# A Mamba stage on one core: one ScalarE table set for Exp and Ln, the copy of the summed states on ScalarE, and u*D as a diagonal block on TensorE

**Trace summary.** The page is one execution under the profiler, slowest core; times in us unless marked ns, Lnnn a source line. Parts: engine busy times, 40 slices in busy tenths (PEclk is TensorE's granted clock), DMA queues, the critical chain, the costliest instruction groups (busy, mean ns, idle before and its releaser), DMA issues. The chain is left out here.

```text
span 2728.8 us, 42267 instructions
## 1 busy us (share of the span) xinstructions
PE 2463.6 (90%) x15334; PEld 1913.6 (70%) x15334; DVE 2243.9 (82%) x2324; ACT 1967.5 (72%) x2841; POOL 1900.0 (70%) x1213
## 2 busy tenths in 40 slices
PE   5999998798698999999999999999999999977894
PEld 4888887565366777777777777776777777767563
DVE  6788886564189999899998998999999999998564
ACT  3656555365588788788887887878888888783563
POOL 1211212242289999999999998988989889897573
PEclk8999999899899999999999999999999999999897
DMA  1211212523313133041330421303203123061233
GB/s 54 68 48 46 69 46 67 120 83 87 103 42 117 37 116 125 20 133 50 99 121 21 136 81 53 125 9 117 95 31 125 31 95 117 2 186 40 65 107 131
DMA packets 143234, 219.62 MB, mean 80 GB/s; under 512 B 27077, under 2 KB 109893, under 8 KB 143045
## 3 DMA queue, kind: packets, MB, share of 16 engines
q1 hardware_dynamic: 134884, 194.84, 22.6%
q0 software_dynamic: 8160, 22.29, 2.9%
HBM read 174.56 MB, written 42.53 MB: 80 GB/s over the span
## 5 line engine op out<-in xcount | busy, mean ns | idle before, releaser
L1520 POOL TENSOR_TENSOR m_state<-m_state,m_c_all 128x1024 f32<-128x1024 f32 x512 | 1199.3, 2366 | 127.3 <-DVE m_state L1627 124.4
L1627 DVE TENSOR_TENSOR_SCAN m_state<-m_decay,m_ps_d 128x1024 f32<-128x1024 f32 x512 | 1151.8, 2273 | 96.6 <-ACT m_decay L1686 47.7
L1686 ACT ACTIVATE m_decay<-m_dt,m_aneg 128x511 f32<-128x511 f32 x1024 | 663.9, 709 | 20.1 <-DVE m_state L1627 19.4
L1964 PEld LDWEIGHTS m_ps_d<-m_bdiag,m_duT 128*128 128x128 f32 x4096 | 499.6, 195 | 98.7 <-issue 74.6
L1964 PE MATMUL m_ps_d<-m_bdiag,m_duT 128*128 128x128 f32 x4096 | 511.5, 279 | 18.6 <-DVE m_state L1627 16.6
L1977 PE MATMUL m_ps_y<-k_ident,m_state 128*128 128x128 f32 x4096 | 519.4, 273 | 6.7 <-POOL m_state L1520 6.5
L1977 PEld LDWEIGHTS m_ps_y<-k_ident,m_state 128*128 128x128 f32 x4096 | 466.7, 142 | 66.9 <-issue 56.1
L1615 DVE TENSOR_TENSOR m_ps_d<-m_ps_u,m_b_all 128x1024 f32<-128x1024 f32 x256 | 315.5, 1232 | 34.1 <-ACT m_ps_u L1723 17.8
L1871 PE MATMUL m_ps_f<-k_w_2a,k_w_1b 128*128 128x512 f32 x512 | 256.9, 627 | 42.1 <-ACT m_up L1783 31.4
L1896 PE MATMUL m_ps_f<-m_up,k_w_1b 128*128 128x512 f32 x512 | 231.9, 596 | 0.7 <-ACT m_up L1783 0.7
L280 POOL TENSOR_TENSOR a_trig_lo<-a_trig,a_trig_hi 128x2048 fp32r<-128x2048 f32 x16 | 75.3, 4706 | 160.7 <-ACT a_trig_hi L560 160.7
(11 more groups left out here) (228 smaller groups left out, 4295.9 us busy)
## 6 DMA issues: line engine op xcount, KB each, us to landing
m_c_all<-m_bc_rows SPq DMA_DIRECT2D x128, 512.0 KB, 7.0
m_b_all<-m_bc_rows SPq DMA_DIRECT2D x64, 512.0 KB, 7.3
out<-m_xw SPq DMA_DIRECT2D x32, 512.0 KB, 3.3
a_w_2a<-x SPq DMA_DIRECT2D x16, 512.0 KB, 4.6
a_xres<-x SPq DMA_DIRECT2D x16, 512.0 KB, 5.4
x<-a_xout SPq DMA_DIRECT2D x16, 512.0 KB, 3.3
k_w_2a<-x SPq DMA_DIRECT2D x16, 512.0 KB, 4.5
m_xw<-out SPq DMA_DIRECT2D x16, 512.0 KB, 8.7
```

The costliest lines, as they stand in the source:

```text
L1520: nc.gpsimd.tensor_tensor(s, s, c_all[:, n, :, :], ALU.mult).then_inc(weighed, 1)
L1627: nc.vector.tensor_tensor_scan(state[:, r, :, :].rearrange("p n t -> p (n t)"), decay[:, r, :, :].rearrange("p n t -> p (n t)"), ps_d[i % ...
L1686: ins = nc.scalar.activation(decay[:, r, j, 1:S], dt_sb[:, c % DR, 1:S], ACT.Exp, scale=aneg[:, c, n:n + 1])
L1964: ins = nc.tensor.matmul(ps_d[1][:, j, t * P:(t + 1) * P], duT[:, c % DR, t, :], bdiag[:, n // 2, TT * j + t, :], start=True, stop=True)
```

**Old kernel.**

- time, median of 3 executions: 2732.64 us (2729.53 to 2733.69)
- span of the profiled execution: 2728.8 us
- TensorE matmul busy: 2463.6 us, 90%
- VectorE busy: 2243.9 us, 82%
- ScalarE busy: 1967.5 us, 72%
- GpSimd busy: 1900.0 us, 70%
- granted TensorE clock, mean: 0.968

**Reference program.**

```python
h = _rmsnorm(x, norm_w)                                  # per token, width 256
u, z = jnp.split(h @ in_proj_w, 2, axis=-1)              # DI = 512 channels each
u = jax.nn.silu(_causal_depthwise_conv(u, conv_w, conv_b))     # K = 4 taps
xdbl = u @ x_proj_w                                      # R + 2N = 64 + 32 columns
dt_r, Bm, Cm = xdbl[..., :R], xdbl[..., R:R + N], xdbl[..., R + N:]
dt = jax.nn.softplus(dt_r @ dt_proj_w + dt_proj_b)
A = -jnp.exp(A_log)                                      # (512, N = 16)
def step(hst, inp):
    dt_t, B_t, C_t, u_t = inp
    hst = jnp.exp(dt_t[..., None] * A) * hst + dt_t[..., None] * B_t[:, None, :] * u_t[..., None]
    return hst, jnp.einsum('bdn,bn->bd', hst, C_t)
y = scan(step) + u * D
y = y * jax.nn.silu(z)
return x + y @ out_proj_w
```

**Patch.** ScalarE loads one table set for Exp and Ln in place of the set for Exp, so softplus needs no load between its two functions and none after; the two loads around each SiLU pair remain. The value that the table gives for ln(1) is measured once at the start and taken off each logarithm by one more ScalarE pass (`sp_cut`), for which GpSimd waits. The copy of `ps_y` moves from VectorE, after scan 9, 17, 25 and 1 of the next item, to ScalarE, between the Exp and the Ln half of the softplus at the same numbers. VectorE's pass that adds u*D goes; TensorE first multiplies u by a 128x128 diagonal of D into the output bank, and the four transposes then add to it. The diagonals are built once. Declarations of semaphores are left out of the diff.

```diff
--- before.py
+++ after.py
@@ -1195,9 +1195,12 @@
         tap = kept["w_1b"][:, 2 * KT * DI:].rearrange("p (c k q) -> p c k q", c=CT, k=K)
         nw = sb("nw", [P, KT])
         dsk = sb("dsk", [P, CT])
+        skip = sb("skip", [P, CT, P])
         aneg = sb("aneg", [P, CT, N])
         id_sb = kept["ident"]
         neg_half = sb("neg_half", [P, TT])
+        unit = sb("unit", [P, 1])
+        ln_one = sb("ln_one", [P, 1])
         minus = sb("minus", [P, TT])
         eps = sb("eps", [P, TT])
         xin = kept["w_2a"][:, CT * S:CT * S + TT * D].rearrange("p (t d) -> p t d", t=TT)
@@ -1397,7 +1402,7 @@
                             sp.dma_start(view[half * (P // 2):(half + 1) * (P // 2), :, q, :],
                                          ROUTE["w1b"][:, cols].rearrange("(e r) f -> r e f", r=P // 2))\
                                 .then_inc(kept_loaded, 16)
-                    sp.wait_ge(skipped, CT * (NB - 1))
+                    sp.wait_ge(y_full, CT * (NB - 1))
                     sp.wait_ge(du_ready, CT * (NB - 1))
                     sp.dma_start(kept["w_2a"][:, :].rearrange("p (q e) -> p q e", e=ER),
                                  ROUTE["w2aT"].rearrange("(q p) e -> p q e", p=P)).then_inc(kept_loaded, 16)
@@ -1486,7 +1491,7 @@
 
                 h, b = st.half(o), st.item(o)
                 n = CT * b + k
-                pool.wait_ge(sp_log, n + 1)
+                pool.wait_ge(sp_cut, n + 1)
                 pool.wait_ge(sp_back, n + 1)
                 nc.gpsimd.tensor_tensor(sp_l[:, :], sp_l[:, :], sp_a[:, :], ALU.subtract).then_inc(sp_fix, 1)
                 pool.wait_ge(sp_fix, n + 1)
@@ -1550,6 +1555,7 @@
             nc.vector.memset(neg_half[:, :], -0.5).then_inc(consts_set, 1)
             nc.vector.memset(minus[:, :], -1.0).then_inc(consts_set, 1)
             nc.vector.memset(eps[:, :], EPS).then_inc(consts_set, 1)
+            nc.vector.memset(unit[:, :], 1.0).then_inc(set_up, 1)
             nc.vector.memset(wdt[R:RX, :], 0.0).then_inc(set_up, 1)
             nc.vector.memset(xd[RX:RX + 1, :], 1.0).then_inc(set_up, 1)
             nc.vector.memset(up[:, :, 0:PAD], 0.0).then_inc(set_up, 1)
@@ -1572,6 +1578,11 @@
                 for k in range(K):
                     nc.vector.tensor_scalar(tap[:, c, k, :], id_sb[:, :], cw[:, c, k:k + 1], None,
                                             ALU.mult).then_inc(set_up, 1)
+            dve.wait_ge(o_loaded, 16 * 2)
+            for c in range(CT):
+                nc.vector.tensor_scalar(skip[:, c, :], id_sb[:, :], dsk[:, c:c + 1], None,
+                                        ALU.mult).then_inc(skip_set, 1)
+
             def dt_relu(st, o, k):
 
                 b = st.item(o)
@@ -1582,25 +1593,14 @@
                 nc.vector.scalar_tensor_tensor(out=dt_sb[:, k % DR, :], in0=f_bank("DT", k)[:, :], scalar=0.0,
                                                in1=sp_e[:, :], op0=ALU.max, op1=ALU.add).then_inc(dt_part, 1)
 
-            def y_read(st, o, c):
-
-                b = st.item(o)
-                dve.wait_ge(summed, UN * b + NP * (c + 1))
-                if c or st.has(o - 1):
-                    dve.wait_ge(y_full, CT * b + c)
-                nc.vector.tensor_copy(y_sb[:, :, :], ps_y[:, :, :]).then_inc(y_out, 1)
-
             def gate(st, o, c):
 
                 h, b = st.half(o), st.item(o)
                 n = CT * b + c
-                f = f_bank("Y", c)
                 dve.wait_ge(y_full, n + 1)
-                nc.vector.scalar_tensor_tensor(out=f[:, :], in0=u_sb[h][:, c, :], scalar=dsk[:, c:c + 1],
-                                               in1=f[:, :], op0=ALU.mult, op1=ALU.add).then_inc(skipped, 1)
-                dve.wait_ge(skipped, n + 1)
                 dve.wait_ge(z_ready, n + 1)
-                nc.vector.tensor_tensor(z_sb[h][:, c, :], f[:, :], z_sb[h][:, c, :], ALU.mult).then_inc(gated, 1)
+                nc.vector.tensor_tensor(z_sb[h][:, c, :], f_bank("Y", c)[:, :], z_sb[h][:, c, :],
+                                        ALU.mult).then_inc(gated, 1)
 
             def scale(st, o, i):
@@ -1630,10 +1630,6 @@
                                                      ALU.mult, ALU.add).then_inc(scanned, 1)
                     if i % 2 == 0 and i + 2 < UN and st.has(0):
                         scale(st, 0, i + 2)
-                    if i == 1 and st.has(-1):
-                        y_read(st, -1, 3)
-                    if i in (9, 17, 25) and st.has(0):
-                        y_read(st, 0, (i - 9) // 8)
                     if i in (2, 10, 18) and st.has(0):
                         dt_relu(st, 0, i // 8 + 1)
                     if i == 4 and st.has(-1):
@@ -1645,8 +1641,6 @@
                         nc.vector.tensor_tensor(xw[:, 2 * v:2 * v + 2, :], xw[:, 2 * v:2 * v + 2, :],
                                                 f_bank("O", v)[:, :].rearrange("p (t d) -> p t d", d=D),
                                                 ALU.add).then_inc(o_added, 1)
-                    if i == 12 and st.has(0) and not st.has(-1):
-                        dve.wait_ge(o_loaded, 16 * 2)
                     if i in (12, 21, 28) and st.has(0):
                         gate(st, 0, (i - 12) // 8)
                     if i == 14 and st.has(2) and st.has(1):
@@ -1662,13 +1656,18 @@
 
         @block.scalar
         def _(act):
-            nc.scalar.preload_act_table_set("exp_and_others")
+            nc.scalar.preload_act_table_set("natural_log_exp_and_others")
+            act.wait_ge(set_up, 1)
+            nc.scalar.activation(ln_one[:, :], unit[:, :], ACT.Ln).then_inc(ln_set, 1)
+            act.wait_ge(ln_set, 1)
+            nc.scalar.activation(ln_one[:, :], ln_one[:, :], ACT.Copy, scale=-1.0).then_inc(ln_set, 1)
+            act.wait_ge(ln_set, 2)
             act.wait_ge(placed, 1)
             nc.scalar.activation(aneg[:, :, :].rearrange("p k n -> p (k n)"), ps_a, ACT.Exp).then_inc(a_ready, 1)
             act.wait_ge(a_ready, 1)
             nc.scalar.activation(aneg[:, :, :], aneg[:, :, :], ACT.Copy, scale=-1.0).then_inc(a_neg, 1)
             act.wait_ge(a_neg, 1)
-            act.wait_ge(set_up, 4)
+            act.wait_ge(set_up, 5)
             act.wait_ge(placed, 2)
             nc.scalar.activation(wdt[RX:RX + 1, :], ps_u[RX:RX + 1, :], ACT.Copy).then_inc(bias_set, 1)
             act.wait_ge(w_loaded, 16 * 4)
@@ -1687,7 +1686,7 @@
                                                scale=aneg[:, c, n:n + 1])
                 ins.then_inc(decay_ready, 1)
 
-            def softplus(st, o, k):
+            def softplus_in(st, o, k):
 
                 b = st.item(o)
                 n = CT * b + k
@@ -1698,12 +1697,25 @@
                 nc.scalar.activation(sp_a[:, :], f[:, :], ACT.Abs).then_inc(sp_abs, 1)
                 act.wait_ge(sp_abs, n + 1)
                 nc.scalar.activation(sp_e[:, :], sp_a[:, :], ACT.Exp, scale=-1.0).then_inc(sp_exp, 1)
+
+            def softplus_out(st, o, k):
+
+                n = CT * st.item(o) + k
                 act.wait_ge(sp_exp, n + 1)
                 nc.scalar.activation(sp_a[:, :], sp_e[:, :], ACT.Identity, bias=1.0).then_inc(sp_sum, 1)
                 act.wait_ge(sp_sum, n + 1)
                 nc.scalar.activation(sp_l[:, :], sp_a[:, :], ACT.Ln).then_inc(sp_log, 1)
-                nc.scalar.preload_act_table_set("exp_and_others")
                 nc.scalar.activation(sp_a[:, :], sp_a[:, :], ACT.Identity, bias=-1.0).then_inc(sp_back, 1)
+                act.wait_ge(sp_log, n + 1)
+                nc.scalar.activation(sp_l[:, :], sp_l[:, :], ACT.Identity, bias=ln_one[:, 0:1]).then_inc(sp_cut, 1)
+
+            def y_read(st, o, c):
+
+                b = st.item(o)
+                act.wait_ge(summed, UN * b + NP * (c + 1))
+                if c or st.has(o - 1):
+                    act.wait_ge(y_full, CT * b + c)
+                nc.scalar.activation(y_sb[:, :, :], ps_y[:, :, :], ACT.Copy).then_inc(y_out, 1)
 
             def to_duT(st, o, c):
@@ -1772,7 +1784,13 @@
                             nc.scalar.activation(hT[:, k, :], f_bank("T", k)[:, :], ACT.Copy,
                                                  scale=nw[:, k:k + 1]).then_inc(hT_ready, 1)
                     if i in (1, 9, 17) and st.has(0):
-                        softplus(st, 0, i // 8 + 1)
+                        softplus_in(st, 0, i // 8 + 1)
+                    if i == 1 and st.has(-1):
+                        y_read(st, -1, 3)
+                    if i in (9, 17, 25) and st.has(0):
+                        y_read(st, 0, (i - 9) // 8)
+                    if i in (1, 9, 17) and st.has(0):
+                        softplus_out(st, 0, i // 8 + 1)
                     if i in (2, 3, 9, 10) and st.has(1):
                         b, c = st.item(1), (2, 3, 9, 10).index(i)
                         act.wait_ge(u_full, CT * b + c + 1)
@@ -1807,7 +1825,8 @@
                         nc.scalar.activation(bt[st.half(1)][:, :, :].rearrange("p (q g) t -> p q g t", q=Q), f,
```

(15 more changed lines are left out.)

**Predicted.** The prediction had VectorE's scan set the pace, with no engine having much room. Half of VectorE's 5.7 us saving, 2.8 us an item, over 16 items made 45 us off, giving 2688 us, likely 2655 to 2728.

**Outcome.** Faster: a run takes 1.4% less time than it did.

| | before | after |
|---|---|---|
| time, median | 2732.34 us (2729.53 to 2733.69) | 2695.98 us (2691.3 to 2699.43) |
| ratio, 95% interval | | 0.9864 (0.985 to 0.9878) |
| span of the profiled execution | 2728.8 us | 2693.7 us |
| TensorE / VectorE / ScalarE / GpSimd busy, us | 2463.6 / 2243.9 / 1967.5 / 1900.0 | 2489.5 / 2159.6 / 1862.9 / 1900.4 |

The change takes off 36 us, 1.4%. Of the 35.1 us between the two profiled spans all but 2.5 us lie in the Mamba stage: from the start of the first scan to the start of the last it is 1770.3 us before and 1737.7 us after, by the 512 scans in the two traces.

A forecast was written before the change was run, and what follows sets the result against it.

The forecast's parts named there:

- VectorE loses 5.7 us an item, and half of it is seen: Mamba stage: four copies (672 ns) and four u*D passes (745 ns) leave VectorE; 2.8 us an item gained, 45 us over 16.
- u*D counted as a gain like the copy: VectorE in the Mamba stage: four u*D passes of 745 ns an item counted with the copies in the 5.7 us saved.
- VectorE's wait for TensorE grows and that for decays shrinks: Scans on VectorE, idle 45.4 of 800 us, half for each; these shifts were its ground for counting half the saving.
- ScalarE gives 10.3 us of loads and gets 5.0 us of passes: ScalarE, per item: eight table loads of 1283 ns go; four copies and four more passes come, each taken at 0.63 us.
- room that covers most of the copy's wait: ScalarE's new copy waits in order for the block's sum; ring of four and freed loads cover most; no size given.
- TensorE gets 4.0 us an item and comes to about 109 us: TensorE: four added f32 matmuls over 512 columns, about 1.0 us each, raise its busy time from 104.9 us an item.
- TensorE as the true bound, near 2760 us: Strongest rival: TensorE's 4.0 us an item shows in full, 64 us, less shorter waits; no own chance, slower overall 0.10.

**Why the time fell as forecast, but not for the reason forecast.**

**The main cause.** The gain of 36 us is that of the one table set together with the copy of the summed bank on ScalarE. The table set alone took the time from 2733 to 2717.1 us, the copy beside it to 2697.1 us, and u*D on TensorE on top to 2696.0 us, which is within the spread. With all of the change but the table set the time was 2734.2 us, no gain. So the copy needs the table set:

| | copy on VectorE | copy on ScalarE |
|---|---|---|
| Exp and Ln in two sets, u*D on VectorE | 2733 us (before) | not run |
| Exp and Ln in two sets, u*D on TensorE | 2726.4 us | 2734.2 us |
| Exp and Ln in one set, u*D on TensorE | 2715.4 us | 2696.0 us (after) |
| Exp and Ln in one set, u*D on VectorE | 2717.1 us | 2697.1 us |

With the loads in place the copy on ScalarE costs 8 us; without them it brings 19 to 20 us. The table set brings 11 to 16 us with the copy on VectorE and 38 us with it on ScalarE.

The clock of TensorE is not the cause. Its granted mean was 0.968 of full speed before and 0.973 after, but it was 0.973 as well with the table loads put back, and that kernel took 2734.2 us.

**How.** ScalarE does its work in a fixed order, and a decay behind a softplus waits for the whole block. A unit is one pair of states for one block of 128 channels, 32 of them make an item (a batch row), and each has one scan. Between the decays of units 11 and 12 the block took 6.4 us before, 4.6 us after, and 6.7 us with the copy moved and the loads kept. A mean over items 3 to 15, worked out from the starts of the scans in the traces (idle us of VectorE just before the scan of a unit), shows what each meant; the softplus blocks that also hold a copy stand ahead of the decays of units 4, 12 and 20:

```
scan of unit                           4     5     7     9    12    13    17    20    29
two sets, copy VectorE, u*D VectorE  0.94  0.56  1.21  1.26  0.00  0.15  1.45  0.22  0.03   (before)
two sets, copy VectorE, u*D TensorE  1.16  0.15  0.89  1.24  0.00  0.95  1.38  0.22  0.74
two sets, copy ScalarE, u*D TensorE  2.07  0.15  0.89  1.24  1.05  0.89  1.43  0.98  1.08
one set,  copy VectorE, u*D TensorE  0.00  0.00  2.18  1.24  0.00  0.98  1.38  0.00  0.76
one set,  copy ScalarE, u*D TensorE  0.10  0.85  0.98  1.24  0.00  1.19  1.43  0.00  1.08   (after)
one set,  copy ScalarE, u*D VectorE  0.10  0.00  2.08  1.24  0.00  0.38  1.43  0.00  0.07
```

With two sets, moving the copy (second row to third) made ScalarE's block ahead of unit 12 longer by 0.35 us (6.37 to 6.72) and brought VectorE there 0.67 us earlier; the sum is 1.02 us, and the wait at unit 12 rose by 1.05 us. At units 4, 12 and 20 together VectorE waits 4.1 us an item with the loads and the copy on ScalarE, 1.4 us with the loads and the copy on VectorE, and 0.1 us after the change. That the loads are absent is what lets VectorE use the time that the copy gave it.

**The forecast, step by step.**
- VectorE loses 5.7 us an item, and half of it is seen. The size was about right (5.0 us by its busy time). An item went from 111.3 to 109.4 us, 1.9 us less where 2.8 were forecast, and the whole gain was 36 us against 45. That these are close is partly luck, since the half was no even share: the copy's part of VectorE's saving, 64 times 672 ns or 43 us, brought 20 us once the loads were gone, the part of u*D, 48 us, brought 1 us, and the other 16 us came from the table set by itself, to which the forecast gave no gain of its own.
- The step that failed: u*D counted as a gain like the copy. The freed time turned into waits. The gate, VectorE's multiplication by silu(z), runs just ahead of the scans of units 5, 13 and 29, and with u*D on TensorE those scans wait 3.1 us an item where they waited 0.45 us with it on VectorE (the wait at unit 7 falls by 1.1 us). The gate itself waits 12.5 us in 800 us for TensorE, where the u*D pass had waited 5.7 us. The pass itself had cost 3.0 us an item.
- VectorE's wait for TensorE grows and that for decays shrinks. In 800 us the scans' wait for TensorE's driving term grew, from 23.0 to 25.8 us; that for decays grew too, from 21.8 to 30.5 us, and did not shrink. With the table set alone it did shrink, to 10.5 us; with the copy moved beside it it was 15.1 us, and moving u*D as well doubled that.
- ScalarE gives 10.3 us of loads and gets 5.0 us of passes, 5.3 us less on balance. Its busy time went from 93.0 to 86.4 us an item, 6.6 us less (668.19 us over 230 scans, 632.04 us over 234). What the forecast did not say is that this is the condition of the gain. It took the freed loads for room that covers most of the copy's wait; put back, they cost 38 us. The copy on ScalarE did wait for the sum of its block, 11.9 us over 29 copies in 800 us.
- TensorE gets 4.0 us an item and comes to about 109 us. The four diagonal matmuls cost 4.1 us by their own records, but the engine's busy time rose by 1.9 us only, from 105.1 to 107.0 us an item (755.35 us over 230 scans, 782.46 us over 234); with the rest of the change and u*D left on VectorE it was 103.5 us (763.19 us over 236).
- TensorE as the true bound, near 2760 us. Refuted: it is busy for 782.5 of 800 us after the change, yet without u*D on either engine, 65 us of matmul time less, the time fell by only 16 us, to 2680.4 us. The Trainium skill's page "Perfetto Trace Analysis", section "Identifying the Most-Contended Engine", calls matmul busy time a poor measure of how close TensorE is to its limit and puts the share of peak arithmetic and the busy share of the weight loads in its place. This trace agrees as far as it goes: 98% busy by matmuls and 76% (607.5 of 800 us) by weight loads, TensorE carried the diagonal matmuls in the same time as without them (2696.0 and 2697.1 us).

**What stays open.** By the starts of the scans, leaving the diagonal matmuls off TensorE gave 1.0 us an item (1737.7 to 1722.3 us for the stage), and leaving the u*D passes off VectorE, 3.0 us an item, gave 0.7 us (1734.0 to 1722.3 us). Which loop of waits through the engines makes up the remaining 108 us or so of an item was not isolated; GpSimd, busy for 751 of 800 us after the change, was not varied.

**What to carry to other kernels.**

When several engines are each over 80% busy in fixed orders, price a change by the block it stands in and not by the sum of busy time: look which instruction of the next engine waits behind that block. Here the copy moved to ScalarE paid only once the blocks there had been shortened: the same move lost 8 us with the table loads in place and gained 19 us without them. Time freed just ahead of an instruction that also waits for another engine can come back as idle time there, as nearly all of u*D's 3.0 us an item did.

**What the runs showed of the hardware.**

- Exp and Ln ran from one loaded set: the load that stood ahead of each Ln, 29 times in 800 us, and the 29 loads back are gone, as the Trainium skill has it in "ScalarE: Activation LUTs", section "Table sets: the hidden batching unit", where `natural_log_exp_and_others` holds both.
- The same page of the Trainium skill, section "What ACT_TABLE_LOAD costs", gives about 1283 ns for a load and 1380 ns more for a drain with each switch. The load is 1283 ns here too. The drain does not show: with the loads put back a pass ends at 2123.79, the load runs from 2123.80, and the Ln starts at 2125.10, so pass and Ln lie 1.31 us apart. In the kernel after, without the load, the same two lie 0.03 us apart (2092.88 to 2092.91).
- A diagonal block over 512 columns, f32, counts for 1.02 us of TensorE's busy time, 29 of them for 29.7 us, and the four transposes that add to it take as long as before (273 ns mean, 17.4 us for 116 in both kernels).
